# One more shared chunk ahead of the routed experts in an attention and mixture-of-experts block

## The chip, the cores and the metric

The kernel runs on one core of a Trainium2 chip. The metric is device time in microseconds of one execution; every run is a single launch that reads all inputs from HBM and writes the result there. The engines are named as in the profile: PE is TensorE, DVE VectorE, ACT ScalarE, POOL GpSimd, SP SyncE, which here only issues DMAs.

## What is computed

Cross-attention of 64 sequences of 64 rows, 128 wide, with 16 heads, is added to its input; then a mixture of experts is added to that. Of the second half, which the change touches:

```python
h = _layernorm(x, ln_g, ln_b).reshape(Tn, D)            # 4096 rows of 128
logits = h @ Wr                                         # 7 routed experts
top_vals, top_idx = jax.lax.top_k(logits, 2)
gates = jax.nn.softmax(top_vals, axis=-1)
# each expert takes the rows that chose it, in order, up to CAPACITY = 366
xe = jnp.zeros((7, CAPACITY, D)).at[idx, pos_c].set(h[tok], mode='drop')
ye = jnp.einsum('ecf,efd->ecd', jax.nn.silu(xe @ W1) * (xe @ W3), W2)   # 512 hidden
out_slots = ye[idx, pos] * (gat * keep)[:, None]
routed = jnp.zeros((Tn, D)).at[tok].add(out_slots)
shared = jax.nn.silu(h @ W1s) * (h @ W3s) @ W2s         # every row
out = x + routed + shared
```

## The kernel before, in words

The 4096 rows are 32 tiles of 128, and a **chunk** is four tiles, so there are eight chunks. The first half of the program (up to about 150 us) is a pipeline over the 32 tiles for the attention. What follows works in **units**: a unit is either one chunk through the shared expert or one routed expert with its 366 rows. Units 0 to `EARLY` - 1 are the early shared chunks, then come the seven routed experts (from `EARLY` to `LATE` - 1), then the shared chunks that are left. Before the change `EARLY` is 6: chunks 0 to 5, the experts, chunks 6 and 7.

A unit has four **slots**, one for each 128 of the 512 hidden columns. In a slot PE runs `up` (lines 780 to 782: three products into each of two banks, since weights and rows are each split in a high and a low part) and `down` of the unit before it (line 811: one tile of 128 rows, four products). ACT takes silu of one bank (977), DVE multiplies it with the other (`gate_slot`, 1312). `up` of a slot waits for the gated product two slots back, so PE and the other two run in step. Each unit's rows must be split first: ACT copies the high part (`split_unit`, 964), and the low part is the difference, formed by POOL for early chunks (`lower_unit`, 505) and by DVE for the rest (1158). The weights of an expert are split likewise (954 and 1324).

While the early chunks run, DVE, POOL and PE work out the routing and fill a table of the rows that each expert takes, in slots 18 to 22 of PE (line 757). DVE reads it and writes `from_row` (1299). That releases POOL, which alone does all of this, in the order of its program:

- 21 gathers, three for each expert, by indirect DMA from HBM (`gather`, 593); four experts ahead of the rest (`AHEAD`);
- between them `add_shared` (574): the sums of an early chunk, which ACT has copied out of the banks to `t_low` (`empty_bank`, 993), are added to the rows `x_sb`, whereupon SP stores that chunk to the output (417);
- then it waits for the table, for `x1_stored` and for `out_stored`: all plain stores of rows to which something will be added by DMA must have landed;
- then 21 scatters that accumulate the experts' outputs into the output in HBM (611). Those of an expert wait until those of the expert before have landed;
- last, for each chunk from `FIRST_ADDED` on, one DMA that accumulates its shared sums to the output (619). SP has stored the plain rows of these chunks early (414).

PE transposes an expert's gathered rows (819) before DVE scales them (`scale_slots`, 1318); for expert 0 this stands behind the drain of the last early chunk (the four `down` steps that no `up` goes with). DVE scales the outputs by the gates (1392) for the scatter. It may write an expert's outputs only when the scatters of two experts before have landed. The sums of the last unit are copied by DVE (1418), and `last_copied` releases the last DMA.

All orders are written out by hand; nothing is planned by a tool.

Of the kernel before, what the change touches and what calls it, by code (L numbers as in the profile page):

```python
# [45 lines left out]
def xattn_moe(nc, x, turned, mask, w_by_in, ln_g, ln_b, wr, w1, w3, w2, w1s, w3s, w2s, normed, out):  # L46
# [7 lines left out]
    FB = F // P  # L54
# [16 lines left out]
    with ExitStack() as stack:  # L71
# [201 lines left out]
        COUNT_SLOT = 9  # L273
        TABLE_SLOTS = {18: (0,), 19: (1, 2), 20: (3, 4), 21: (5, 6), 22: (7,)}
        AHEAD = 4
        FIRST_ADDED = 6

        CHUNKS_OF_SLOT = (2, 3), (4,), (5,), (6,), (7,)
        HIDDEN_SLOTS = len(CHUNKS_OF_SLOT)
        assert NC == CHUNKS_OF_SLOT[-1][-1] + 1  # L280


        EARLY = 6
        LATE = EARLY + E
        UNITS = NC + E

# [136 lines left out]
        def _(pool):  # L423
# [147 lines left out]
            def add_shared(c):  # L571
                pool.wait_ge(emptied, c + 1)
                rows = x_sb[:, c * CH:(c + 1) * CH, :]
                pool.tensor_tensor(rows, rows, t_low[:, c % 2, :, :], ALU.add).then_inc(summed, 1)
# [7 lines left out]
            add_shared(2)  # L582
            lower_unit(5)
            add_shared(3)

            pool.wait_ge(from_ready, 1)
            for n in range(TR):
# [8 lines left out]

            for e in range(AHEAD):
                gather(e)
                if e < 2:
                    add_shared(EARLY - 2 + e)  # L600
            pool.wait_ge(table_ready, 1)
            pool.wait_ge(x1_stored, 16 * (NC - FIRST_ADDED))
            pool.wait_ge(out_stored, 16 * (FIRST_ADDED + 1))
# [22 lines left out]
        def _(pe):  # L626
# [188 lines left out]
            def transpose_slots(e):  # L815
                pe.wait_ge(gathered[e], 16 * EB)
                at_least(pe, xe_ready, e)
                for k in range(EB):
                    ins = pe.transpose(bank[7][:, k * P:(k + 1) * P], xe[:, e, k, :], ident[:, :])
                ins.then_inc(xe_transposed, 1)  # L820
# [12 lines left out]
            for n in range(EARLY):  # L833
                for f in range(FB):
                    slot = n * FB + f
                    if slot:
                        shared_slot(n, f)
                    if slot < HIDDEN_SLOTS:
                        for c in CHUNKS_OF_SLOT[slot]:
                            route(c - 2)  # L840
                            to_hidden(c)
                    if slot in (HIDDEN_SLOTS - 1, HIDDEN_SLOTS):
                        route(NC - 1 - HIDDEN_SLOTS + slot)
                    if slot == COUNT_SLOT:
                        count_choices()
                    for part in TABLE_SLOTS.get(slot, ()):
                        fill_table(part)

            for k in range(CH):
                down(EARLY - 1, k)  # L850
            transpose_slots(0)
            pe.wait_ge(experts_loaded, 48 * E)
            for e in range(E):
                for f in range(FB):
# [31 lines left out]
        def _(act):  # L886
# [70 lines left out]
            def split_unit(n):  # L957

                if is_expert(n):
                    act.wait_ge(xe_ready, n - EARLY + 1)  # L960
                else:
                    act.wait_ge(h_ready, chunk_of(n) + 1)
                at_least(act, up_done, (n - 1) * FB)
                act.activation(unit_part(n, 0), unit_float(n), ACT.Copy).then_inc(unit_high, 1)
# [20 lines left out]
            def empty_bank(c):  # L985
                n = c if c < EARLY else c + E
                act.wait_ge(down_done, down_count(n + 1))
                given = bank[4 + n % 2][:, :].rearrange("p (k d) -> p k d", k=CH)
                if c < FIRST_ADDED:
                    if c < 2:  # L990
                        act.wait_ge(t_stored[c], 16 * (NC // TR))
                    at_least(act, summed, c - 1)
                    act.activation(t_low[:, c % 2, :, :], given, ACT.Copy).then_inc(emptied, 1)
                else:
                    if c == FIRST_ADDED:
                        act.wait_ge(x1_stored, 16 * (NC - FIRST_ADDED))
                    act.activation(x_sb[:, c * CH:(c + 1) * CH, :], given, ACT.Copy).then_inc(emptied, 1)

            for n in range(1, UNITS):

                when = FB if n + 1 == EARLY else 2 if is_expert(n + 1) else 1
                for f in range(FB):
                    if f == when + 1 and n + 1 < UNITS:
                        split_unit(n + 1)
                    silu_slot(n, f)
                    if f == 0 and 2 <= n < EARLY:
                        empty_bank(n - 2)
                    if f == 0 and EARLY <= n + 1 <= LATE:
                        split_weights(n + 2 - EARLY)
                if n + 1 == EARLY:  # L1010
                    empty_bank(EARLY - 2)
                    empty_bank(EARLY - 1)
                    split_unit(EARLY)
                if n == 2:

                    act.wait_ge(gate_exp_in, 1)
                    act.activation(gate_e[:, :], gate_d[:, :], ACT.Exp).then_inc(gate_exp, 1)

            empty_bank(NC - 2)


        @block.vector
        def _(dve):
# [131 lines left out]
            def lower_unit(n):  # L1155

                dve.wait_ge(unit_high, n + 1)
                dve.tensor_tensor(unit_part(n, 1), unit_float(n), unit_part(n, 0).bitcast(F32), ALU.subtract)\  # L1158
                   .then_inc(unit_low, 1)
# [220 lines left out]
            gate_slot(5, 2)  # L1380
            read_table()
            gate_slot(5, 3)
            lower_weights(1)
            scale_slots(0)
            lower_unit(EARLY)

            def gate_output(e, k):
# [60 lines left out]
```

## Time and profile before

| what | value |
|---|---|
| runs before | 308.24, 304.74, 305.8 us, median 305.8 |
| the profiled execution | 303.83 us, of which the span from the first to the last instruction is 302.1 |
| busy in the span | PE 270.5 (90%), DVE 219.5 (73%), POOL 158.8 (53%), ACT 158.2 (52%) |
| mean granted clock of TensorE | 0.985 of full speed |
| moved by DMA | 21.13 MB, mean 70 GB/s |

Times in the profile count from the start of the span. A row of an engine's list in order of time gives the start, the length, the line in the kernel, what is written and read, and, in square brackets, how long the engine had idled before it and what ended that. An idle of 0.3 "issue" on POOL is the time between two of its DMAs. Matmul ends are modelled, so their starts are the safer numbers.

### The profile page before, as it was taken

What the parts mean: (1) busy time and instruction counts of PE and PEld (TensorE: products, weight loads), DVE (VectorE), ACT (ScalarE), POOL (GpSimd) and SP (SyncE); (2) the same over time, 40 slices, a digit from 0 to 9 for tenths busy, and PEclk for the clock granted to TensorE, in tenths of its full rate; (3) what the DMA queues carried; (4) which work ended last, traced back from release to release, by engine and by line L of the source; (5) the groups of instructions that cost most, each with busy time, mean ns of one, the idle gap of its engine ahead of it and who ended that gap; (6) DMA issues with size and microseconds to landing.
All of it is one profiled execution on the core that took longest, in us unless ns stands there. A gap on an engine that the chain in (4) does not pass through costs nothing.

```text
span 302.1 us, 11359 instructions
## 1 busy us (share of the span) xinstructions
PE 270.5 (90%) x4713; PEld 227.3 (75%) x4713; DVE 219.5 (73%) x486; ACT 158.2 (52%) x310; POOL 158.8 (53%) x316
## 2 busy tenths in 40 slices
PE   3699999899999899986699999789968999999990
PEld 2477777678777677765577888679858999998890
DVE  4968999789988788886665778987526777675420
ACT  3167777767767777787543336223234444453220
POOL 5544555355544355688371143121487877666651
PEclk9979999999999999999999999999989999999998
DMA  6931333233333232002225011101032323332236
GB/s 182 282 95 41 109 110 101 79 89 110 109 106 107 70 100 71 4 2 80 72 66 151 1 37 35 35 2 37 18 79 78 46 39 45 31 28 26 26 28 69
DMA packets 27875, 21.13 MB, mean 70 GB/s; under 512 B 2528, under 2 KB 24800, under 8 KB 27824
## 3 DMA queue, kind: packets, MB, share of 16 engines
q1 hardware_dynamic: 23072, 17.12, 19.8%
q0 software_dynamic: 4752, 3.28, 8.8%
q8 instruction: 38, 0.62, 0.8%
q14 instruction: 13, 0.11, 0.1%
HBM read 14.23 MB, written 6.16 MB: 68 GB/s over the span
## 4 chain that ended last, share of the span: by engine, by line
PE 57%; DVE 14%; DMA 10%; issue 8%; POOL 5%; ACT 3%; POOLq 0%; SPq 0%; DVEq 0%; ACTq 0%
PE turned_probs L669 10%; DMA out_rows<-ye,to_row 8%; PE bank L684 6%; PE scores L661 6%; PE turned_probs L811 5%; PE scores L780 4%; PE scores L782 4%; PE scores L781 4%; PE bank L640 4%; PE scores L655 4%; PE bank L636 2%; POOL out_rows L611 2%; PE bank L700 2%; PE bank L637 2%; DVE gated L1312 2%
## 5 line engine op out<-in xcount | busy, mean ns | idle before, releaser
L977 ACT ACTIVATE silu<-scores 128x512 f32<-128x512 f32 (+1 forms) x60 | 32.3, 540 | 77.9 <-PE scores L782 77.8
L1312 DVE TENSOR_TENSOR gated<-silu,scores 128x512 f32<-128x512 f32 (+1 forms) x60 | 36.8, 614 | 37.9 <-ACT silu L977 37.8
L511 POOL TENSOR_TENSOR k_masked<-qk,slot_mask 128x512 f32<-128x512 f32 x32 | 33.3, 1041 | 51.6 <-issue 36.6
L780 PE MATMUL scores<-unit_parts,w_high 128*128 128x512 f32 (+1 forms) x120 | 48.4, 403 | 4.6 <-DVE unit_parts L1158 3.8
L897 ACT ACTIVATE probs_t<-turned_probs 128x1024 f32<-128x1024 f32 x32 | 32.8, 1025 | 31.1 <-PE turned_probs L669 31.1
L1085 DVE TENSOR_REDUCE row_max<-scores 128x16 f32<-128x1024 f32 x32 | 39.2, 1224 | 13.2 <-PE scores L661 11.9
L811 PEld LDWEIGHTS turned_probs<-w_sb,gated 128*128 128x128 f32 x336 | 43.0, 191 | 5.1 <-DVE gated L1312 3.0
L811 PE MATMUL turned_probs<-w_sb,gated 128*128 128x128 f32 x336 | 43.9, 275 | 2.4 <-DVE gated L1312 2.4
L782 PE MATMUL scores<-unit_parts,w_low 128*128 128x512 f32 (+1 forms) x120 | 44.1, 367 | 0.0
L781 PE MATMUL scores<-unit_parts,w_high 128*128 128x512 f32 (+1 forms) x120 | 44.1, 367 | 0.0
L611 POOL DMA_INDIRECT out_rows<-ye,to_row x21 | 33.0, 1574 | 13.2 <-DMA out_rows<-ye,to_row 8.0
L1091 DVE TENSOR_TENSOR shared_room<-scores,row_max 128x1024 f32<-128x1024 f32 x32 | 39.2, 1224 | 1.1
L910 ACT ACTIVATE shared_room<-shared_room,exp_scale 128x1024 f32<-128x1024 f32 x32 | 36.5, 1141 | 5.0 <-DVE shared_room L1091 4.8
L669 PE MATMUL turned_probs<-ident,shared_room 128*128 128x128 f32 x256 | 35.9, 284 | 0.5 <-issue 0.4
L684 PEld LDWEIGHTS bank<-v_block,probs_t 128*32 128x32 f32 x2048 | 21.0, 110 | 15.5 <-issue 14.3
L669 PEld LDWEIGHTS turned_probs<-ident,shared_room 128*128 128x128 f32 x256 | 28.1, 143 | 2.1 <-ACT shared_room L910 0.6
L780 PEld LDWEIGHTS scores<-unit_parts,w_high 128*128 128x128 f32 x120 | 23.1, 193 | 8.0 <-issue 5.5
L593 POOL DMA_INDIRECT shared_room<-normed,from_row x21 | 21.1, 1005 | 12.4 <-DVE from_row L1299 6.6
L684 PE MATMUL bank<-v_block,probs_t 128*32 128x18 f32 x2048 | 24.3, 187 | 3.2 <-DVE att L1110 2.9
L782 PEld LDWEIGHTS scores<-unit_parts,w_low 128*128 128x128 f32 x120 | 23.0, 191 | 2.7
L781 PEld LDWEIGHTS scores<-unit_parts,w_high 128*128 128x128 f32 x120 | 23.2, 193 | 1.4
L661 PE MATMUL scores<-k_masked,qk 32*64 32x256 f32 x512 | 23.0, 408 | 0.0
(191 smaller groups left out, 462.1 us busy)
## 6 DMA issues: line engine op xcount, KB each, us to landing
w_sb<-in_w SPq DMA_DIRECT2D x21, 256.0 KB, 2.8
xc_t<-in_turned SPq DMA_DIRECT2D x32, 128.0 KB, 2.2
out_rows<-x_sb SPq DMA_DIRECT2D x8, 256.0 KB, 2.3
normed<-t_low SPq DMA_DIRECT2D x4, 256.0 KB, 2.9
normed<-shared_room SPq DMA_DIRECT2D x4, 256.0 KB, 2.4
x_sb<-in_x SPq DMA_DIRECT2D x2, 256.0 KB, 3.7
x_sb<-in_x SPq DMA_DIRECT2D x1, 512.0 KB, 6.2
out_rows<-x_sb POOLq DMA_DIRECT2D x2, 256.0 KB, 4.5
```

Source lines behind the costliest of these rows:

```text
L611: pool.indirect_dma_start(out, bass.IndirectOffsetOnAxis(ap=to_row[:, s:s + 1].bitcast(U32), axis=0), ye[:, e % 2, k, :], None, compute_op ...
L661: ins = pe.matmul(bank[g][of, 0:J * S], qk[rows, par, 0, of], k_masked[rows, par, :, of], start=False, stop=True, tile_position=(g * 32, b ...
L669: ins = pe.transpose(turned_probs[:, c // 4, c % 4 * P:(c % 4 + 1) * P], probs[:, c * P:(c + 1) * P], ident[:, :])
L684: ins = pe.matmul(bank[6][rows, pair * W:(pair + 1) * W], probs_t[:, pair, rows], v_block[:, slot, quarter // 2, pair, :, :].rearrange("p ...
L780: pe.matmul(into, w_high[:, m % 2, k, columns], high, start=True, stop=False)
L781: pe.matmul(into, w_high[:, m % 2, k, columns], low, start=False, stop=False)
L782: ins = pe.matmul(into, w_low[:, m % 2, k, columns], high, start=False, stop=True)
L811: ins = pe.matmul(down_bank(n, k), gated[:, n % 2, f, k * P:(k + 1) * P], w2_sb[:, e, f, :], start=(f == 0), stop=(f == FB - 1))
L910: act.activation(probs[:, :], shifted[:, :, :].rearrange("p h k -> p (h k)"), ACT.Exp, scale=exp_scale[:, bass.ds(n, 1)]).then_inc(exp_rea ...
L1085: dve.tensor_reduce(row_max[:, :].rearrange("p (g j) -> p g j", j=J), logits_of_rows, X, ALU.max)\
L1091: dve.tensor_tensor(shifted[:, :, :].rearrange("p (g j) k -> p g j k", j=J), logits_of_rows, row_max[:, :].rearrange("p (g j) -> p g j", j ...
L1312: dve.tensor_tensor(gated[:, n % 2, f, 0:width], silu[:, f % 2, 0:width], bank[2 * (f % 2) + 1][:, 0:width], ALU.mult).then_inc(gated_read ...
```

## The change

Chunk 6 moves from behind the experts to ahead of them: `EARLY` and `FIRST_ADDED` become 7. One chunk, 7, stays behind the experts and is the only one whose shared sums are added by an accumulating DMA. Chunk 6's plain rows are no longer stored early; POOL adds its sums to `x_sb` and SP stores it once. PE transposes expert 0's rows ahead of the last of the shared slots instead of behind the drain. ACT splits expert 0 before it empties the last two banks. On POOL the adds of chunks 4, 5 and 6 stand behind the gathers of experts 1, 2 and 3; before, those of chunks 4 and 5 stood behind the gathers of experts 0 and 1.

```diff
-        FIRST_ADDED = 6
+        FIRST_ADDED = 7
...
-        EARLY = 6
+        EARLY = 7
         LATE = EARLY + E
...
             add_shared(2)
             lower_unit(5)
             add_shared(3)
+            lower_unit(6)
 
             pool.wait_ge(from_ready, 1)
...
             for e in range(AHEAD):
                 gather(e)
-                if e < 2:
-                    add_shared(EARLY - 2 + e)
+                if e:
+                    add_shared(EARLY - 4 + e)
             pool.wait_ge(table_ready, 1)
             pool.wait_ge(x1_stored, 16 * (NC - FIRST_ADDED))
             pool.wait_ge(out_stored, 16 * (FIRST_ADDED + 1))
...
                     slot = n * FB + f
+                    if slot == EARLY * FB - 1:
+                        transpose_slots(0)
                     if slot:
                         shared_slot(n, f)
...
             for k in range(CH):
                 down(EARLY - 1, k)
-            transpose_slots(0)
             pe.wait_ge(experts_loaded, 48 * E)
...
                 if n + 1 == EARLY:
+                    split_unit(EARLY)
                     empty_bank(EARLY - 2)
                     empty_bank(EARLY - 1)
-                    split_unit(EARLY)
...
-            empty_bank(NC - 2)
...
             gate_slot(5, 3)
+            gate_slot(6, 0)
             lower_weights(1)
+            gate_slot(6, 1)
+            gate_slot(6, 2)
             scale_slots(0)
+            gate_slot(6, 3)
             lower_unit(EARLY)
```

POOL before, from the add of chunk 3 to the first scatters (`x_sb<-x_sb,t_low` is an add, `shared_room<-normed,from_row` a gather, `out_rows<-ye,to_row` a scatter; what each waits for stands in brackets):

```order
L574 TENSOR_TENSOR x_sb<-x_sb,t_low 128x512 [waits emptied]
L593 DMA shared_room<-normed,from_row 128x128 [waits t_stored2,t_stored1,t_stored3,t_stored0,from_ready]
L593 DMA shared_room<-normed,from_row 128x128 x2
L574 TENSOR_TENSOR x_sb<-x_sb,t_low 128x512 [waits emptied]
L593 DMA shared_room<-normed,from_row 128x128 x3
L574 TENSOR_TENSOR x_sb<-x_sb,t_low 128x512 [waits emptied]
L593 DMA shared_room<-normed,from_row 128x128 x6
L593 DMA shared_room<-normed,from_row 128x128 [waits out_stored,x1_stored,table_ready]
L593 DMA shared_room<-normed,from_row 128x128 x2
L611 DMA out_rows<-ye,to_row 4224x128 [waits ye_ready] x3
```

POOL after, over the same stretch (`unit_parts<-h_t,unit_parts` is the lowering of chunk 6):

```order
L505 TENSOR_TENSOR unit_parts<-h_t,unit_parts 128x512 [waits unit_high]
L594 DMA shared_room<-normed,from_row 128x128 [waits t_stored2,t_stored1,t_stored3,t_stored0,from_ready]
L594 DMA shared_room<-normed,from_row 128x128 x5
L574 TENSOR_TENSOR x_sb<-x_sb,t_low 128x512 [waits emptied]
L594 DMA shared_room<-normed,from_row 128x128 x3
L574 TENSOR_TENSOR x_sb<-x_sb,t_low 128x512 [waits emptied]
L594 DMA shared_room<-normed,from_row 128x128 x3
L574 TENSOR_TENSOR x_sb<-x_sb,t_low 128x512 [waits emptied]
L594 DMA shared_room<-normed,from_row 128x128 [waits out_stored,x1_stored,table_ready]
L594 DMA shared_room<-normed,from_row 128x128 x2
L612 DMA out_rows<-ye,to_row 4224x128 [waits ye_ready] x3
```

The last add now stands directly in front of the gather that waits for `out_stored`; before, six gathers stood between.

PE before, from the last `down` step of an early slot to the first `up` of expert 0 (`bank<-ident,shared_room` are the transposes):

```order
L811 MATMUL turned_probs<-w_sb,gated 128x128 x4
L811 MATMUL turned_probs<-w_sb,gated 128x128 [waits emptied,gated_ready]
L811 MATMUL turned_probs<-w_sb,gated 128x128 x15
L819 MATMUL bank<-ident,shared_room 128x128 [waits gathered0]
L819 MATMUL bank<-ident,shared_room 128x128 x2
L780 MATMUL scores<-unit_parts,w_high 128x366 [waits unit_low,w_low_ready,gated_ready,unit_high,experts_loaded]
```

PE after, from those transposes on, behind three of the four new slots:

```order
L820 MATMUL bank<-ident,shared_room 128x128 [waits gathered0]
L820 MATMUL bank<-ident,shared_room 128x128 x2
L781 MATMUL scores<-unit_parts,w_high 128x512 [waits gated_ready]
L782 MATMUL scores<-unit_parts,w_high 128x512
L783 MATMUL scores<-unit_parts,w_low 128x512
L781 MATMUL scores<-unit_parts,w_high 128x512
L782 MATMUL scores<-unit_parts,w_high 128x512
L783 MATMUL scores<-unit_parts,w_low 128x512
L812 MATMUL turned_probs<-w_sb,gated 128x128 x4
L812 MATMUL turned_probs<-w_sb,gated 128x128 [waits emptied,gated_ready]
L812 MATMUL turned_probs<-w_sb,gated 128x128 x15
L781 MATMUL scores<-unit_parts,w_high 128x366 [waits unit_low,w_low_ready,gated_ready,unit_high,experts_loaded]
```

A whole shared slot and the drain of 16 products now stand between the transposes and the first `up` of expert 0, where before nothing did.

## Rows read from the trace of the kernel before

**Rows 1.** The chain of waits, in order of time: start us, us, what.

```profile
260.08 3.28 DMA out_rows<-ye,to_row
...
289.16 3.91 DMA out_rows<-ye,to_row
...
295.51 1.30 POOLq L71
```

**Rows 2.** POOL in order of time, from chunk 3's add to the end.

```profile
207.10 1.30 POOL L574 TENSOR_TENSOR x_sb<-x_sb,t_low 128x512 f32<-128x512 f32 x1 [7.84 <-ACT t_low L993]
214.95 1.25 POOL L593 DMA_INDIRECT shared_room<-normed,from_row  x1 [6.55 <-DVE from_row L1299]
...
218.16 0.95 POOL L593 DMA_INDIRECT shared_room<-normed,from_row  x1 [0.30 <-issue]
...
220.58 0.96 POOL L593 DMA_INDIRECT shared_room<-normed,from_row  x1 [0.16 <-issue]
...
233.02 0.94 POOL L593 DMA_INDIRECT shared_room<-normed,from_row  x1 [0.30 <-issue]
...
236.82 1.63 POOL L611 DMA_INDIRECT out_rows<-ye,to_row  x1 [0.30 <-issue]
...
285.45 1.55 POOL L611 DMA_INDIRECT out_rows<-ye,to_row  x1 [2.02 <-DMA out_rows<-ye,to_row]
...
293.36 1.38 POOL L619 DMA_DIRECT2D out_rows<-x_sb  x1 [2.64 <-DMA out_rows<-ye,to_row]
295.53 1.28 POOL L619 DMA_DIRECT2D out_rows<-x_sb  x1 [0.79 <-DVE x_sb L1418]
```

**Rows 3.** Line 417, SP's six stores of early chunks, with their landing.

```profile
L417 SPq DMA_DIRECT2D out_rows<-x_sb x6: 372/372/376, 178.2 to 225.4; - x6
...
DMA to landing us min/median/max: 2.3/2.3/3.0
```

**Rows 4.** PE in order of time, the first row of each stage.

```profile
214.78 1.05 PE L811 MATMUL turned_probs<-w_sb,gated 128*128 128x128 f32 x8
216.47 3.84 PE L811 MATMUL turned_probs<-w_sb,gated 128*128 128x128 f32 x32 [0.64 <-DVE gated L1312]
220.78 0.55 PE L819 MATMUL bank<-ident,shared_room 128*128 128x128 f32 x3 [0.47 <-DMA shared_room<-normed,from_row]
223.41 0.40 PE L780 MATMUL scores<-unit_parts,w_high 128*128 128x366 f32 x1 [2.09 <-DVE unit_parts L1158]
...
230.53 0.40 PE L780 MATMUL scores<-unit_parts,w_high 128*128 128x366 f32 x1 [0.99 <-DVE unit_parts L1158]
...
273.86 0.47 PE L780 MATMUL scores<-unit_parts,w_high 128*128 128x512 f32 x1
...
282.02 0.48 PE L780 MATMUL scores<-unit_parts,w_high 128*128 128x512 f32 x1
...
291.17 0.83 PE L879 MATMUL turned_probs<-w_sb,gated 128*128 128x128 f32 x6
```

**Rows 5.** Busy time: stretch, length, PE, PEld, DVE, ACT, POOL, granted clock, DMA, GB/s.

```profile
224.50:227.90 3.40, 3.40 (x14) 3.32 (x14) 1.38 (x3) 1.99 (x4) 2.76 (x3) 0.50 0.44 113
```

**Rows 6.** DVE in order of time, experts 0 and 1.

```profile
229.74 0.53 DVE L1158 TENSOR_TENSOR unit_parts<-xe_t,unit_parts 128x366 fp32r<-128x366 f32 x1
...
233.72 0.54 DVE L1312 TENSOR_TENSOR gated<-silu,scores 128x366 f32<-128x366 f32 x1 [0.87 <-ACT silu L977]
234.17 0.34 DVE L1392 TENSOR_SCALAR ye<-turned_probs,slot_gate 128x128 f32<-128x128 f32 x1
...
236.93 0.53 DVE L1158 TENSOR_TENSOR unit_parts<-xe_t,unit_parts 128x366 fp32r<-128x366 f32 x1
...
237.88 0.34 DVE L1392 TENSOR_SCALAR ye<-bank,slot_gate 128x128 f32<-128x128 f32 x1
```

**Rows 7.** Line 619, the two accumulating stores at the end: landing.

```profile
DMA to landing us min/median/max: 4.5/4.5/4.6
```

**Rows 8.** Line 1270, 207 to 211 us: ns min/median/max, first and last start.

```profile
L1270 DVE TENSOR_TENSOR shared_room<-lane_row,lo_b x3: 678/684/1775, 207.2 to 210.3; 128x1024 bf16<-128x1024 bf16 x3
```

## The prediction

> **What bounds the kernel now.** I read the chain of waits first, from its end backwards, then each engine in order of time over the last third of the span. The last link is GpSimd's second accumulating store at 295.5 us [rows 1], and before it the chain is almost nothing but the scatters of the experts' outputs: from 256 us on it runs through POOL and its DMAs, not through TensorE. [Rows 2] are POOL's own. It starts the gathers at 214.95 us, as soon as VectorE has written the row numbers, and from then on pauses only for the 0.3 us between issues and for its own scatters to land. At the end the rhythm is fixed: three scatters 1.86 us apart (285.45 to 289.16), 3.3 until the third has landed, 0.27 to the next issue, 7.27 us an expert. The last one lands at 289.16 + 3.91 = 293.07; the store that adds chunk 6 goes out at 293.36, the one that adds chunk 7 at 295.53.
>
> TensorE's list [rows 4] is the second chain. It idles where the early chunks end: 0.64 us before the drain of chunk 5 at 216.47, 0.47 before the transposes of expert 0 at 220.78, 2.09 before the experts at 223.41, together 3.2; after that its clock is granted at half, 1.2 GHz, for 3.4 us [rows 5]. The experts end at 273.86, the remaining two shared chunks at 291.17, and the last copy lets POOL go at 295.53.
>
> So two chains end almost together: POOL could have issued its last store at 293.36 + 1.38 + 0.30 = 295.04, the copies held it until 295.53. A change that helps TensorE alone is worth at most that 0.5 us; what it does to POOL counts one for one.
>
> **The change, part by part.**
>
> *TensorE, chunk 6 ahead of the experts.* The last down step of the early slots begins at 214.78 and takes a little under 1 us (a drain of four such steps took 3.84). From 215.6, instead of idling and draining, TensorE now has four shared slots of an up and a down step; in the tail four of them were 291.17 - 282.02 = 9.15 [rows 4], 2.27 each without the end. They start at 215.6, 217.9, 220.1 and, behind 0.33 of transposes, 222.7. The gathered rows of expert 0 were there before 220.78, so transposes at 222.4 wait for nothing. The drain began 1.69 after the last down step had begun (214.78 to 216.47), with table work of VectorE between; now that down step begins near 224.1, the drain near 225.7, and after 3.6 the experts start at 229.3. Expert 0 was ready 2.63 after its transposes began (220.78 to 223.41), so by about 226: nothing to wait for. The start is 5.9 later than 223.41.
>
> Expert 0 itself took 7.12 [rows 4], partly at half clock. Without an idle stretch I expect no such fall; its length is then VectorE's: in the next expert the second gate stands 3.19 after the start, and 3.21 more pass to the step that lowers the next unit [rows 6], of which two output scalings (0.34 each, 0.26 without their overlap) are absent in expert 0; TensorE follows 0.79 later (229.74 to 230.53). 3.19 + 3.21 - 0.52 + 0.79 = 6.67, so expert 1 starts at 236.0 instead of 230.5, 5.5 later (bounds 5.0 and 5.9). The tail loses a chunk: 273.86 + 5.5 = 279.4, plus 282.02 - 273.86 = 8.16 for the chunk that is left, plus 295.53 - 291.17 = 4.36 to the last store: 291.9, 3.6 ahead of 295.53. This is the gain, and it is off the path unless POOL keeps up.
>
> *GpSimd, one lowering and one add more.* The lowering of chunk 6, of the shape of an add (1.3 us), is queued ahead of the gathers. It waits for ScalarE's split of that chunk, which stands two slots before the row numbers are read, and POOL idled 6.55 before 214.95, so it costs nothing. Were the split late, each us past 213.6 would delay all gathers by one; nothing says so.
>
> Three adds instead of two stand among the gathers. With an add between them two gathers started 220.58 - 218.16 = 2.42 apart, without one the step is 0.94 + 0.30 = 1.24 [rows 2]: +1.18. Their inputs, ScalarE's copies of chunks 4, 5 and 6, are ready near 218 (a silu after 215.6), 226 (the end of the last slot and a split) and 230 (the end of the drain); the adds come at 222.9, 227.8 and 232.7. No wait there.
>
> *The wait for the stores.* Behind the adds, ahead of expert 4's gathers, POOL waits until every plain store of the early chunks has landed; nine gathers and all 21 scatters are queued behind it. Before, the last of these stores went out at 225.4 and took 2.3 [rows 3], so it was done at 227.7, while POOL came to the wait only at 233.02: 5 us of cover, made by six gathers. Now the last store is chunk 6's, its add is the instruction just ahead of the wait, and the cover is gone. POOL ends that add at 234.0, SyncE issues the store, 2.3 to its landing, 0.3 to the next issue: 236.65. Without the wait the gather would have followed the add by 0.2, so the price is 2.4 (bounds 2.2, and 3.1 with the slowest landing of the six, 3.0).
>
> For this landing the Trainium skill ("DMA: Bandwidth & Descriptors", section "Anatomy of one DMA — SWDGE (gpsimd) path") has a fit, some 2.0 us fixed plus the bytes at 436 GB/s, made on GpSimd's path; for 256 KB that is 2.6, where the row of SyncE's path has 2.3. By the fit the sum would be 0.3 larger.
>
> Expert 4's gathers start 236.65 - 233.02 = 3.6 later (1.18 + 2.4), and so does the first scatter: 240.4 instead of 236.82. Do the outputs bind there? VectorE's first and third of expert 0 began 3.64 and 7.35 after expert 1 had started [rows 6]; from 236.0 that is 239.6 and 243.35, and 0.6 later (0.34 of its own, 0.27 to the issue) they can go: 240.2 and 243.95, where POOL would issue at 240.4 and 244.2. It is close; I add 0.2 (0 to 0.9).
>
> From there the chain of scatters has nothing that could absorb a delay: the gathers of two more experts, then 7.27 an expert. Later outputs do not bind: already expert 0's first had a lead of 2 us (234.17 + 0.6 against 236.82), of which 5.5 - 3.8 are lost, and TensorE's 7.2 us an expert, (273.86 - 230.53) / 6, is less than POOL needs with gathers between. Last landing: 293.07 + 3.8 = 296.9; last store 297.15 instead of 295.53: **+1.6 us**.
>
> *The last store.* Only one accumulating DMA is left behind the scatters. The two took 4.5 and 4.6 to land [rows 7], the first mostly alone, so I give the second no discount; 0.6 is the most I can see in their overlap. Behind its issue stand 302.1 - 295.53 = 6.57 us as before.
>
> **Sum.** Against the profiled execution, 303.83 us (the span of 302.1 and 1.73 around it): 303.83 + 1.6 = 305.4. The three runs have a median of 305.8, 2.0 above that execution; with the same step on it the prediction is **307.4 us**, 0.5% more. One per cent, 3.1 us, is about what a measurement of this kernel can tell from no change, so this counts as "same".
>
> **The rivals.**
>
> *TensorE sets the end.* If the scatters kept pace, 291.9 would rule: 3.6 faster, 302.2. They would have to end 1.5 us before today's 293.07, and nothing in the change shortens their chain. 4%.
>
> *The wait is free.* If the store had landed when POOL arrives, only the add counts: 293.07 + 1.2 + 0.3 = 294.55, 1.0 faster, 304.8; with 0.6 off the last landing, 304.2. Against it: that store cannot be issued before POOL's own add in front of the wait. 8%.
>
> *Two engines on one port.* One of three equal comparisons of VectorE took 1.78 instead of 0.68 [rows 8], the one beside POOL's add of 207.10 [rows 2]. The third add, at 232.7, may now meet VectorE's lowering of the next expert's weights. If POOL is the one held, by up to 1.1, the end moves by +2.7: 308.5. 15%. This is the case that the Trainium skill describes ("SBUF — State Buffer", section "Who interferes with whom"): a VectorE instruction with both inputs in SBUF and a GpSimd instruction that reads SBUF contend, and whoever issues first holds the other.
>
> *Expert 0 at half clock, slower than before.* If TensorE's clock still falls as expert 0 begins, and for two such stretches as in [rows 5], 6.8 us at half speed cost up to 3.4. Expert 1 starts at 239.4, its third output can go at 247.35 where POOL is ready at 244.2, and the end moves by 1.4 + 3.2 = 4.6: 310.4. It decides from the point where expert 1 starts later than 236.2; each us beyond is on the path. Against it: the idle stretch that came before the fall is filled. 10%.
>
> **How the numbers follow.** The forecast has 63%, the port 15%, half clock 10%, the free wait 8%, TensorE's end 4%. The forecast's bounds are +0.6 (a discount of 0.6 on the last landing, a wait of 2.2 and no late output) and +3.0 (the slowest landing and outputs 0.9 late): 306.4 to 308.8. The port's case lies inside, at the top; a landing a little slower with it gives 309.0, and the free wait reaches down to 304.2, of which I take the part above 305.2. Faster by over 1% is the TensorE case alone, 0.04; slower by over 1% is half clock and what of the port's case meets a slow landing, 0.13; the rest is 0.83.
>
> **What would show it.** TensorE without a pause over 1 us from 214 to its end, no half clock near 225, experts from 229.3, its work done near 291. In POOL's list an idle of some 2.6 us, ended by a store to out_rows, ahead of expert 4's gathers; the first scatter near 240.5, the last landing near 297, the last store released by it and not by the copies. I am wrong if POOL has no such idle, or if the scatters run at another rhythm than 7.27.

## The result, and the profile after

Four executions of the changed kernel had a median of 309.49 us (309.04 to 310.28), four of the kernel before 305.81: ratio 1.0129, interval 1.0086 to 1.0173. It is slower, by 1.3% where 0.5% was forecast (307.4, range 305.2 to 309.0). The profiled execution took 309.61 us, with a span of 307.9.

Its unchanged first part was longer by 1.59 us (the first gather at 216.54 instead of 214.95 [rows 2]), so I count from the first gather of each profile. POOL in order of time, as in [rows 2]:

```profile
211.86 1.28 POOL L505 TENSOR_TENSOR unit_parts<-h_t,unit_parts 128x512 fp32r<-128x512 f32 x1 [1.89 <-ACT unit_parts L966]
216.54 1.25 POOL L594 DMA_INDIRECT shared_room<-normed,from_row  x1 [3.40 <-DVE from_row L1300]
...
234.24 1.30 POOL L574 TENSOR_TENSOR x_sb<-x_sb,t_low 128x512 f32<-128x512 f32 x1
238.62 0.96 POOL L594 DMA_INDIRECT shared_room<-normed,from_row  x1 [3.08 <-DMA out_rows<-x_sb]
...
242.39 2.15 POOL L612 DMA_INDIRECT out_rows<-ye,to_row  x1 [0.31 <-issue]
...
264.05 1.99 POOL L612 DMA_INDIRECT out_rows<-ye,to_row  x1 [0.30 <-issue]
...
271.73 2.08 POOL L612 DMA_INDIRECT out_rows<-ye,to_row  x1 [0.30 <-issue]
...
293.83 1.56 POOL L612 DMA_INDIRECT out_rows<-ye,to_row  x1 [3.63 <-DMA out_rows<-ye,to_row]
...
301.16 1.38 POOL L620 DMA_DIRECT2D out_rows<-x_sb  x1 [2.05 <-DMA out_rows<-ye,to_row]
```

The added lowering is hidden, as forecast: POOL idles 3.40 us behind it. The uncovered store wait is there, 3.08 us. Expert 4's gathers stand 22.08 behind the first gather (before 18.07: 4.01 later, 3.6 forecast), the first scatter 25.85 behind it (before 21.87: 3.98 later, 3.8 forecast). So far the sum held. But the last store's issue stands at 84.62 instead of 80.58, 4.04 later where 1.6 was forecast: the 2.17 us that one store fewer should have given back are gone. Three scatters last 2.0 to 2.15 us instead of 1.55, and one landing is slow. The chain of waits (start us, us, what), as in [rows 1]:

```profile
235.57 2.29 DMA out_rows<-x_sb
...
281.37 3.30 DMA out_rows<-ye,to_row
...
288.65 4.92 DMA out_rows<-ye,to_row
```

From the first scatter on, against the kernel before: 1.57 more for the three long scatters (0.60 + 0.44 + 0.53), 1.62 for the landing that took 4.92; before had 0.5 of long issues of its own (a gather of 1.29 and a scatter of 1.70) and a last landing of 3.91 [rows 1], 0.6 above the usual 3.3. 1.57 + 1.62 - 0.5 - 0.6 = 2.1, which is, to 0.1, what was not given back: 58.77 us pass from the first scatter to the last store, where before 58.71 passed. VectorE in order of time shows what runs where a long scatter begins:

```profile
235.19 1.52 DVE L1325 TENSOR_TENSOR w_low<-w_sb,w_high 128x512 fp32r<-128x512 f32 x2
...
241.50 0.34 DVE L1397 TENSOR_SCALAR ye<-turned_probs,slot_gate 128x128 f32<-128x128 f32 x1
...
242.35 1.28 DVE L1325 TENSOR_TENSOR w_low<-w_sb,w_high 128x512 fp32r<-128x512 f32 x2
...
263.90 1.29 DVE L1325 TENSOR_TENSOR w_low<-w_sb,w_high 128x512 fp32r<-128x512 f32 x2
...
271.10 1.28 DVE L1325 TENSOR_TENSOR w_low<-w_sb,w_high 128x512 fp32r<-128x512 f32 x2
```

Each of the three began 0.04 to 0.63 us after VectorE had begun its subtraction of the next expert's weights (242.39 after 242.35, 264.05 after 263.90, 271.73 after 271.10). TensorE, as in [rows 4]:

```profile
224.05 0.49 PE L820 MATMUL bank<-ident,shared_room 128*128 128x128 f32 x3
...
227.35 3.84 PE L812 MATMUL turned_probs<-w_sb,gated 128*128 128x128 f32 x32 [0.52 <-DVE gated L1313]
230.94 0.41 PE L781 MATMUL scores<-unit_parts,w_high 128*128 128x366 f32 x1
...
237.85 0.40 PE L781 MATMUL scores<-unit_parts,w_high 128*128 128x366 f32 x1 [1.85 <-DVE unit_parts L1159]
...
293.41 0.39 PE L881 MATMUL turned_probs<-w_sb,gated 128*128 128x128 f32 x2
```

From the first gather to the first expert there is no pause above 0.52 us, and the experts start 14.40 behind the first gather instead of 8.46: 5.94 later, 5.9 forecast. Ahead of expert 1 it pauses for 1.85 us, until VectorE has lowered that expert's rows; no pause over 1 us had been forecast. TensorE ends 7.4 us ahead of the last store: its gain lies off the path.

### The profile page after: what moved, and what is told of

Read it like the earlier page. It is cut to its first block, busy times and chain, and to the rows that moved or that the text cites. A ratio compares the mean times of both kernels' runs of the same rounds, so it can differ in the third digit from the quotient of the medians.

```text
span 307.9 us, 11358 instructions
## 1 busy us (share of the span) xinstructions
PE 271.9 (88%) x4713; PEld 228.0 (74%) x4713; DVE 220.0 (71%) x485; ACT 157.6 (51%) x310; POOL 161.4 (52%) x317
## 4 chain that ended last, share of the span: by engine, by line
PE 49%; POOL 15%; DVE 12%; issue 10%; DMA 9%; ACT 2%; POOLq 0%; SPq 0%; DVEq 0%; ACTq 0%
PE turned_probs L670 10%; DMA out_rows<-ye,to_row 7%; POOL shared_room L594 7%; PE scores L662 7%; PE bank L685 6%; POOL out_rows L612 6%; PE scores L656 4%; PE bank L641 3%; PE turned_probs L812 3%; PE scores L781 2%; PE bank L701 2%; PE bank L637 2%; PE scores L783 2%; PE scores L782 2%; PE bank L638 2%
## 5 line engine op out<-in xcount | busy, mean ns | idle before, releaser
L612 POOL DMA_INDIRECT out_rows<-ye,to_row x21 | 34.4, 1638 | 14.7 <-DMA out_rows<-ye,to_row 9.6
L685 PE MATMUL bank<-v_block,probs_t 128*32 128x18 f32 x2048 | 25.0, 188 | 2.8 <-DVE att L1111 2.4
L662 PE MATMUL scores<-k_masked,qk 32*64 32x256 f32 x512 | 23.8, 416 | 0.1
```

The source lines that it names most:

```text
L612: pool.indirect_dma_start(out, bass.IndirectOffsetOnAxis(ap=to_row[:, s:s + 1].bitcast(U32), axis=0), ye[:, e % 2, k, :], None, compute_op ...
L662: ins = pe.matmul(bank[g][of, 0:J * S], qk[rows, par, 0, of], k_masked[rows, par, :, of], start=False, stop=True, tile_position=(g * 32, b ...
L685: ins = pe.matmul(bank[6][rows, pair * W:(pair + 1) * W], probs_t[:, pair, rows], v_block[:, slot, quarter // 2, pair, :, :].rearrange("p ...
```

## The experiments

**Theory A:** the uncovered store wait delays POOL's chain. **Theory B:** expert 0's outputs, 5.5 us later by TensorE's new order, delay it at the same place. **Theory C:** scatters are held by VectorE's subtraction, which now lies under their starts.

**One cause at a time.** The changed kernel with expert 4's gathers ahead of the wait:

```diff
+            gather(AHEAD)
             pool.wait_ge(table_ready, 1)
...
-                if e + AHEAD < E:
+                if e and e + AHEAD < E:
                     gather(e + AHEAD)
```

> The changed kernel with the three gathers of expert 4 ahead of the wait for the stores instead of behind it, so that they cover the landing of chunk 6's store. Theory A (the uncovered wait is what delays the scatters): the idle of 3.1 us in POOL's list is gone, the first scatter comes 3 us sooner after the row numbers are there, and the time falls by about 3 us, to 306.5. Theory B (the outputs of expert 0, which come 5.5 us later than before, bind the first scatters just as late): the idle moves to the first scatters, which come only 0.3 us sooner, and the time stays within 0.5 us of the changed kernel's 309.5.

307.77 us, ratio to the kernel before 1.0052 (1.0011 to 1.0093). In POOL's list the idle time did not go, it changed its releaser:

```profile
234.00 1.23 POOL L594 DMA_INDIRECT shared_room<-normed,from_row  x1 [0.16 <-issue]
...
241.03 1.80 POOL L613 DMA_INDIRECT out_rows<-ye,to_row  x1 [3.07 <-DVE ye L1398]
```

The first scatter stands 26.18 behind the first gather, no earlier than with the wait (25.85). (The last store, at +85.07, is late by a landing of 5.5 us of expert 5's scatters, the place where 4.92 were measured above.) The other half, the wait without the rest, is the kernel before with its two adds moved behind the gathers of experts 2 and 3:

```diff
-                if e < 2:
-                    add_shared(EARLY - 2 + e)
+                if e >= 2:
+                    add_shared(EARLY - 4 + e)
```

> The kernel before, with one thing of the change: the adds of chunks 4 and 5 stand behind the gathers of experts 2 and 3 instead of 0 and 1, so that the last add is right in front of the wait and the landing of its store is uncovered. No chunk moves and no add is added. Theory A: a wait of about 3 us appears in POOL's list ahead of expert 4's gathers, and since expert 0's outputs are early here, the scatters and the end move by 3 less the 0.5 us that the last copies held the end before: +2.5 us on the kernel before, 308.3. Theory B says the same of this kernel in which the outputs are early; if the time stays at 305.8, both are wrong on the chain of scatters.

309.24 us, ratio 1.0127 (1.0067 to 1.0187); POOL waits 3.08 for the store, and the first scatter stands at +25.32. And TensorE's order alone: seven early chunks, but chunk 6 added by DMA at the end as before, and POOL's last add covered by three gathers.

```diff
-        FIRST_ADDED = 7
+        FIRST_ADDED = 6
...
-                if e:
+                if 1 <= e <= 2:
                     add_shared(EARLY - 4 + e)
```

> Seven early chunks on TensorE, but chunk 6 is still added by DMA behind the scatters: POOL adds chunks 4 and 5 alone, behind the gathers of experts 1 and 2, and three gathers cover the store wait. Theory A (the uncovered wait makes the loss, TensorE's order is free): expert 4's gathers 18 to 18.5 us after the first gather, the first scatter at +22, no idle ahead of it, time as before, 305.5 to 306.3. Theory B (expert 0's outputs, 5.5 us later, bind by themselves at the same place): POOL idles some 4 us ahead of the first scatter, released by VectorE's first output, the scatter stands near +26, and the time is 308.5 to 310.

309.01 us, ratio 1.0115 (1.0067 to 1.0163):

```profile
234.63 0.94 POOL L594 DMA_INDIRECT shared_room<-normed,from_row  x1 [0.94 <-DMA out_rows<-x_sb]
...
242.53 1.63 POOL L612 DMA_INDIRECT out_rows<-ye,to_row  x1 [4.46 <-DVE ye L1397]
```

The first scatter is at +26.48, with 4.46 us of idle time for VectorE's first output. In this execution TensorE's clock was granted at half, 0.50, from about 237 to 240.5 us, which delayed the changed kernel's first scatter by 0.8 us in the executions shown further down; by this estimate 0.8 of the 4.46 is the clock's. So A and B are both right: each alone delays the first scatter by 3.5 to 4.6 us against the first profile of the kernel before (21.87), by 2.7 to 3.8 against its two later ones (22.66 and 22.67), and costs about 1% (1.0127 and 1.0115, both intervals from 1.0067); together they cost no more, because they end at the same point.

**The transposes put back** behind the drain (TensorE's transposes, VectorE's scaling and ScalarE's split, as before):

```diff
-                    if slot == EARLY * FB - 1:
-                        transpose_slots(0)
...
                 down(EARLY - 1, k)
+            transpose_slots(0)
...
-            scale_slots(0)
             gate_slot(6, 3)
+            scale_slots(0)
```

> The changed kernel with expert 0's transposes, VectorE's scaling of them and ScalarE's split put back behind the last shared slot and the drain, as in the kernel before. Theory A (the store wait alone decides): TensorE pauses some 2 us ahead of expert 0, but POOL's list is unmoved, the first scatter stands at +25.9 again, the time is within 0.5 us of the changed kernel. Theory B (expert 0's outputs bind as well): expert 1 starts 2.5 to 3.5 us later, POOL waits as long for VectorE's outputs ahead of or among the first scatters, 311.5 to 313.

310.52 us, ratio 1.018 (1.0126 to 1.0234), 2.0 above the changed kernel on that chip (308.57).

```profile
243.58 1.64 POOL L612 DMA_INDIRECT out_rows<-ye,to_row  x1 [2.08 <-DVE ye L1396]
```

POOL now waits twice: 3.08 for the store and then 2.08 for expert 0's first output, and its first scatter stands at +27.65. Theory B; the transposes ahead of the last slot were worth 2 us here.

**The long scatters.** The subtraction replaced by a multiplication of one input by zero for experts 1 to 6 and, behind them, chunk 7 (the low parts of their weights are left out):

```diff
-                    ins = dve.tensor_tensor(w_low[:, m % 2, k, :], w_float(m)[k], w_high[:, m % 2, k, :].bitcast(F32), ALU.subtract)
+                    if m < 2:
+                        ins = dve.tensor_tensor(w_low[:, m % 2, k, :], w_float(m)[k], w_high[:, m % 2, k, :].bitcast(F32), ALU.subtract)
+                    else:
+                        ins = dve.tensor_scalar(w_low[:, m % 2, k, :], w_float(m)[k], 0.0, None, ALU.mult)
```

> The changed kernel, with VectorE's subtraction of the experts' weights (both inputs in SBUF) for experts 1 to 6 replaced by a multiplication of one input by zero, same shape and place; so the experts' low weight parts are left out of the sums. Theory A (a scatter's issue that begins while that subtraction runs is held by it): no scatter lasts over 1.65 us, the chain is 1.5 us shorter, 307.7 to 308.4, ratio to the kernel before near 1.008. Rival B (the stretching is of the DMA's own): scatters of 2.0 us remain, the time is that of the changed kernel, 309.5.

306.75 us, ratio 1.0024 (0.9993 to 1.0055). No scatter of 2 us was left, but four of 1.71 to 1.78: theory C, though one-input instructions hold a scatter too, for less. All scatters together got only 0.9 us shorter (33.56 instead of 34.42), of the 1.8 between this kernel and the changed one beside it (308.57); VectorE's instruction is also shorter, so this run alone sizes nothing. A cleaner one keeps all work and moves the subtraction behind a unit's third gate:

```diff
                             scale_slots(e + 1)
+                    if f == 2:
                         lower_weights(e + 2)
```

> The changed kernel, VectorE's subtraction of the next expert's weights put one step later, behind the third gate of a unit instead of ahead of it, some 0.7 us later against the scatters; all sums as before. Theory A (a scatter's issue that begins while the subtraction runs is held, one that began before it is not): the first scatter, which began 0.04 us after the subtraction, now begins ahead of it and lasts 1.6 instead of 2.15; the second one of expert 2, 0.15 behind the start, likewise; the scatters of 2 us stand wherever the subtraction now runs at a scatter's start and nowhere else; about 1 us off the chain, ratio to the kernel before near 1.007. Rival B (the long issues belong to the scatter's place, such as the first of all): the same scatters last 2.0 to 2.15 us, ratio near 1.0105 to 1.013.

305.68 us, ratio 0.9996 (0.9959 to 1.0032). Because the changed kernel had not run on that chip, both ran side by side on it once more:

> The changed kernel once more, on the same chip as the next run, so that the two are compared directly. Theory A: 2.0 to 2.2 us for the first scatter, the second of expert 2 and the second of expert 3; ratio to the kernel before 1.010 to 1.013. Rival B: as on the third chip, where the later subtraction gave no loss against the kernel before, the changed kernel too is at 1.000 to 1.005, and the place of the subtraction is worth nothing.

> The changed kernel with the later subtraction once more. Theory A: no scatter above 1.8 us, the chain from the first gather to the last store 81.8 us instead of 82.9 (84.6 with a slow landing), and the time below that of the changed kernel beside it by 1.0 us or more. Rival B: the same time within 0.5 us.

The changed kernel 307.68 us (ratio 1.0067, 1.0035 to 1.0099), the later subtraction 305.58 (0.9985, 0.9951 to 1.0019). POOL of the latter:

```profile
239.15 1.64 POOL L612 DMA_INDIRECT out_rows<-ye,to_row  x1 [0.30 <-issue]
241.09 1.81 POOL L612 DMA_INDIRECT out_rows<-ye,to_row  x1 [0.30 <-issue]
...
295.28 1.38 POOL L620 DMA_DIRECT2D out_rows<-x_sb  x1 [2.05 <-DMA out_rows<-ye,to_row]
```

and where its subtraction stands:

```profile
240.16 1.29 DVE L1325 TENSOR_TENSOR w_low<-w_sb,w_high 128x512 fp32r<-128x512 f32 x2
```

The first scatter now begins ahead of it and lasts 1.64; the second begins under it and lasts 1.81. The chain, 81.94 from the first gather (213.34), is 1.0 shorter than in the changed kernel's execution beside it (82.96); the time fell by 2.1. That 1.0 is not all of the held scatters: the execution beside it is one in which the first scatter came 0.8 later and only one scatter was held (the table and rows below). Against the second execution of the changed kernel, with the same place of the first scatter and three held ones, the stretch from the first scatter to the last store is 56.13 instead of 57.09, and that 1.0 is theirs (all scatters together 33.29 us instead of 34.42). The second us of the time is in no row.

Over the 17 profiles other than that of the one-input kernel, 29 scatters began while the subtraction had more than 0.25 us left: 26 of them took 1.65 to 2.16 us, three 1.55 to 1.57. Of the 306 that began beside neither this nor VectorE's lowering of a unit, none took over 1.64, and the median is 1.56. The three are no exceptions. The subtraction is two instructions of 0.68 us, the second begun 0.60 behind the first:

```profile
L1325 DVE TENSOR_TENSOR w_low<-w_sb,w_high x16: 679/684/916, 221.0 to 278.3; 128x512 fp32r<-128x512 f32 x16
```

(ns min/median/max of one, in the changed kernel.) By how long after its start a scatter began, the scatter took 2.15 at 0.04 us, 1.91 at 0.24, 1.65 at 0.49, and 1.55 to 1.57 at 0.54 to 0.57, which are the three; then again 2.08 at 0.63, 1.94 at 0.77, 1.70 at 1.01 and 1.55 at 1.17. What a scatter loses is what is left of the one instruction that runs at its start, less about 0.1 us.

**What is to be gained.** Expert 4's gathers ahead of the wait, and the six gathers of experts 5 and 6, which stood in threes ahead of the scatters of experts 1 and 2, spread two, two, one, one over the experts, so that some stand where POOL waits for landings anyway:

```diff
+            gather(AHEAD)
+            blocks = [(e, k) for e in range(AHEAD + 1, E) for k in range(EB)]
+            ahead_of = (2, 2, 1, 1, 0, 0, 0)
...
-                if e + AHEAD < E:
-                    gather(e + AHEAD)
+                for _ in range(ahead_of[e]):
+                    gather_block(*blocks.pop(0))
```

> The changed kernel with expert 4's gathers ahead of the wait, and the six gathers of experts 5 and 6 spread: two ahead of the first scatters, two ahead of expert 1's, one each ahead of expert 2's and 3's, where POOL waits for its scatters to land anyway. Under both theories POOL then has nothing to wait for in front of the first scatters but expert 0's outputs; the sets of three gathers between the scatters, which stretched two steps of the rhythm from 7.3 to 9.5 and 10.2 us, shrink. I expect the end 4 to 5 us sooner than the changed kernel, 305, and TensorE's end still earlier than the last landing.

301.93 us, ratio 0.991 (0.9875 to 0.9945): faster than the kernel before, and with that than the changed one, whose ratios are above 1; the gain is larger than expected (305).

```profile
239.59 2.06 POOL L618 DMA_INDIRECT out_rows<-ye,to_row  x1 [0.30 <-issue]
...
261.76 1.43 POOL L593 DMA_INDIRECT shared_room<-normed,from_row  x1 [0.30 <-issue]
263.49 1.58 POOL L618 DMA_INDIRECT out_rows<-ye,to_row  x1 [0.30 <-DMA out_rows<-ye,to_row]
...
292.47 1.39 POOL L626 DMA_DIRECT2D out_rows<-x_sb  x1 [1.94 <-DMA out_rows<-ye,to_row]
```

The first scatter is no earlier (25.91 behind its first gather at 213.68), but POOL has filled the idle time with gathers, and the last store stands at +78.79, where the kernel before has 80.58 to 81.62. The same spreading in the kernel before (0, 2, 2, 2):

> The kernel before with the same spreading (two gathers ahead of the scatters of experts 1, 2 and 3 each, expert 4's ahead of the wait). Its scatters end some 3 us sooner, but the copies of the last shared chunk held its end already, so if TensorE's chain is as close behind as the profile says, the time falls by 0.5 us only, to 305.3. If it falls by 2 us or more, the last copies were not the second bound.

304.75 us, ratio 0.9994 (0.9962 to 1.0026). Its last store waits for VectorE's last copies:

```profile
293.61 1.37 POOL L625 DMA_DIRECT2D out_rows<-x_sb  x1 [3.73 <-ACT x_sb L1003]
296.56 1.30 POOL L625 DMA_DIRECT2D out_rows<-x_sb  x1 [1.58 <-DVE x_sb L1424]
```

So here spreading pays only where TensorE has the time that moving chunk 6 gave it. The spread gathers with the later subtraction:

> The kernel with the spread gathers (ratio 0.991, first scatter 2.06 us beside the subtraction), with the same later place of VectorE's subtraction. Theory A: the first scatter lasts 1.6, the chain gets 0.3 to 0.5 us shorter, ratio 0.989 to 0.991. Rival B: no change in the first scatter; or TensorE, whose next unit waits for the lowered unit some 0.2 us more, gets the bound: ratio 0.991 to 0.995.

305.41 us, ratio 0.9981 (0.9944 to 1.0017), where the spread gathers alone had 0.991 on another chip. The rival: the later subtraction delays the unit that follows, experts are 7.72 apart instead of 7.18 (249.41 - 241.69 against 249.53 - 242.35), and POOL's last store waits 3.13 us for VectorE's last copies (296.28, at +81.54).

**How far one profile carries.** The changed kernel ran again on the chip of the runs on the order, the transposes and the one-input instruction:

> The changed kernel itself, on the chip of the next three runs. Theory (each loss is part of the program): the ratio to the kernel before is again near 1.013, POOL waits about 3.1 us for the store ahead of expert 4's gathers, three scatters that begin while VectorE's subtraction of weights is running last 2.0 us or more, and the third scatter of expert 5 lands after some 4.9 us. Rival (chance): scatters and landings are at 1.55 and 3.3 us in this profile, and its span is 2 to 3 us shorter than that of the first profile.

308.57 us, ratio 1.0103 (1.0055 to 1.0152). The store wait (3.08) and the three long scatters (2.16, 2.00, 2.09) repeated; the slow landing did not (3.39), nor did the 84.62. Then two single executions of each kernel:

> The kernel before, unchanged. In all three profiles of the changed kernel TensorE's clock was granted at half for 3.4 us near 142 us and the first gather stood at 216.0 to 216.6; in the one profile of the kernel before it was not, and the gather stood at 214.95. Theory (chance between executions): one of two profiles of the kernel before also has it, with the first gather near 216. Rival (it belongs to the kernel): the first gather stands at 213.3 to 215.1 in both.

> As the run ahead of it, a second execution of the kernel before, for the same question; and from the first gather to the last store's issue 80 to 81 us again.

> The changed kernel. Theory (chance): one of two profiles lacks the half clock near 142 us and has its first gather at 213.3 to 215.1. Rival (it belongs to the kernel): the first gather stands at 216 or later in both. In either case the stretch from the first gather to the last store is 82.9 to 84.6 us.

> As the run ahead of it, a second execution of the changed kernel, for the same question.

They took 305.85 and 303.51 us (before), 304.47 and 305.40 (changed): by themselves these four show no loss, as the part ahead of the first gather differs by up to 2.9 us among them. With the earlier profiles, read from POOL's list:

| execution | first gather | first scatter | last store issued | end of span |
|---|---|---|---|---|
| before, first profile | 214.95 | +21.87 | +80.58 | +87.15 |
| before, second | 216.11 | +22.67 | +81.62 | +87.99 |
| before, third | 213.62 | +22.66 | +81.60 | +88.08 |
| changed, first | 216.54 | +25.85 | +84.62 | +91.36 |
| changed, second | 216.62 | +25.80 | +82.89 | +89.28 |
| changed, third | 216.01 | +26.62 | +82.96 | +89.69 |
| changed, fourth | 213.24 | +26.68 | +82.96 | +89.36 |
| changed, fifth | 214.19 | +26.68 | +83.09 | +89.51 |

The first gather stands between 213.6 and 216.1 in the kernel before and between 213.2 and 216.6 in the changed one: that part differs from execution to execution. A half clock near 142 us does not decide it: the changed kernel's fourth execution had one and the earliest gather of all. The changed stretch is longer in each: the means of the last column are 87.74 and 89.84, 2.1 us apart, the medians 87.99 and 89.51, 1.5 apart. And the profile that the prediction was made from has the shortest chain of the three. POOL and VectorE of the second:

```profile
250.24 2.00 POOL L611 DMA_INDIRECT out_rows<-ye,to_row  x1 [0.30 <-issue]
...
258.25 1.83 POOL L611 DMA_INDIRECT out_rows<-ye,to_row  x1 [0.30 <-issue]
```

```profile
250.10 1.28 DVE L1324 TENSOR_TENSOR w_low<-w_sb,w_high 128x512 fp32r<-128x512 f32 x2
```

Here scatters of the kernel before are held as well, for 0.7 us together, and gathers for more. In the first profile, with the half clock of [rows 5], this subtraction stood 0.5 later (249.41, 34.46 behind the first gather, against 33.99 here), and held less. The changed kernel, too, has two forms. Busy time by stretch (columns as in [rows 5]) of its third execution, the one beside the later subtraction, and its POOL:

```profile
238.40:241.80 3.40, 3.40 (x16) 3.40 (x16) 1.07 (x2) 1.99 (x4) 2.53 (x3) 0.52 0.13 39
```

```profile
242.63 1.63 POOL L612 DMA_INDIRECT out_rows<-ye,to_row  x1 [1.09 <-DVE ye L1397]
245.27 1.62 POOL L612 DMA_INDIRECT out_rows<-ye,to_row  x1 [1.00 <-DVE ye L1397]
```

TensorE's clock is granted at half, 1.2 GHz, as expert 1 begins, so expert 0's outputs bind (1.09 and 1.00 us) and the first scatter is 0.8 later. But now only one scatter is held by it (1.75, at 278.95), and the chain is as long as in the second execution (82.96 against 82.89). Three of the five executions of the changed kernel had this form.

## Why the prediction was wrong

*TensorE, the added lowering, the adds, no engine or copy at the end:* right in the main. The start of the experts (5.9) and TensorE's early end came as worked out. A stretch without a pause over 1 us did not: TensorE waited 1.85 for VectorE ahead of expert 1, though VectorE's pace there was in the sum (6.67 for expert 0, measured 6.91). The half clock, given 10%, came in three of five profiles, an expert later than I had put it.

*The store wait:* right in kind and place, 0.5 too small (3.08 of idle time, 2.6 forecast). The landing took 2.29, as in [rows 3], but POOL's next issue came 0.76 behind it, not 0.3. The Trainium skill ("DMA: Bandwidth & Descriptors", section "Anatomy of one DMA — SWDGE (gpsimd) path") has a fit for GpSimd's path that gives an estimate of 2.6 for such a transfer; the landing measured here, on SyncE's path, is shorter, and it was the step behind the landing that I had too small.

*Expert 0's outputs:* right that it is close. I added 0.2 for them; the runs show that they are a second bound of the same size, which decides in three of five executions.

*The chain behind the first scatter* is the step that failed: "From there the chain of scatters has nothing that could absorb a delay: the gathers of two more experts, then 7.27 an expert", so that one store fewer gives back 2.2 of 3.8. In the profile after, nothing was left of these 2.2: held scatters took 1.57 and a slow landing 1.62, less what the kernel before had of the same. Both terms stood at zero with no bound. I had the mechanism of the first among the rivals, two engines on one port, but looked for it at an add and not at the 21 scatters whose issues are the chain. At that add the two did meet, and VectorE was the one held: its subtraction at 235.19, begun under POOL's add of 234.24, took 1.52 instead of 1.28, while the add kept its 1.30. The Trainium skill's page that I named there ("SBUF — State Buffer", section "Who interferes with whom") says that whoever issues first holds the other; the traces agree: the subtraction was held by an add begun ahead of it, a scatter begun under the subtraction is held until the instruction in progress ends, one begun ahead of it is not.

*The base:* one profile of the kernel before gave the rhythm, and of the three taken it was the execution with the fewest held issues. Its last store stands at +80.58, in the two others at +81.60 and +81.62. Against these two, the last store of the changed kernel's other four executions (+82.89 to +83.09) is only 1.3 to 1.5 later, near the forecast 1.6, and 1.9 to 2.7 us were given back behind the first scatter. That is in part luck: three of the four had the first scatter 0.8 later than the first two executions and then hardly a held one. So the failure of the step is shown for the profiled execution; whether the three timed with it had the slow landing, no trace shows. The three timed comparisons give 1.0129, 1.0103 and 1.0067 (3.7, 2.9 and 2.1 us), of which only the last (3.5 to 9.9 parts in a thousand) holds the forecast 0.5%.

*The range* had the port once (1.1) and the slowest landing of a plain store (0.7), but no term for a slow landing of scatters, and the port not thrice; it should have reached to 1.6 + 1.6 + 1.6 above 305.8, 310.6. What stays open: the 1.6 and 0.8 us by which the first two timed comparisons exceed the profiles' 2.1; why some landings take 4.9 us; and what sets the granted clock.

## What to carry to other kernels

When one move makes two waits end at the same point, taking either away shows nothing; look for work that can fill the idle time instead, as the spread gathers did. Where a chain is made of short issues on GpSimd, ask what VectorE runs at each of their starts and how much of that instruction is left, and put the held issues into the range: the phase changes from execution to execution. A rhythm read from one profile needs a second one before a gain of 1% is argued from it.

## What the runs showed of the hardware

A scatter's issue of 1.55 us is held to as much as 2.16 when it begins under VectorE's subtraction with both inputs in SBUF, by about what is left of the 0.68 us instruction that runs at its start; the subtraction, 1.28 us, keeps its length under a scatter. Begun under POOL's own add of two inputs, the subtraction was the one held, to 1.52. Under a multiplication with one input scatters were still held, to 1.78. The landing of a scatter took 3.3 us in the median; of expert 5's, one took 4.92 in the changed kernel's first execution and 3.39 in its second, and 5.5 with expert 4's gathers ahead of the wait. TensorE's clock fell to half as expert 1 began in three of five executions of the changed kernel, behind a wait of 1.83 to 1.85 us between two experts that the two without the fall have as well (1.83 and 1.85).
